# Residual plus bias moved to the head of GpSimd's turn in an eight-sequence transformer kernel

### Which function is being tuned?

```python
x = x + attn(layernorm(x))
x = x + ffn(layernorm(x))

def attn(x):
    q, k, v = (heads(x @ W + b) for W, b in ((Wq, bq), (Wk, bk), (Wv, bv)))
    q, k, v = layernorm per head of 8 channels, each with its scale and bias
    probs = softmax(q @ k.T * HD ** -0.5)
    return (probs @ v) @ Wo + bo

def ffn(x):
    return (silu(x @ wg.T) * (x @ wu.T)) @ wd.T    # weights are integers / 127
```

### What does the change do?

In `turn` of GpSimd, `residual(i - 1)` stands before the first norm's power and the squares of V, where it stood behind them. Its waits are unchanged: the load of `x_res`, and `x2_done` of the sequence before.

```diff
             def turn(i, phase):
+                if "b" in PHASES[phase]:
+                    residual(i - 1)
                 if "e" in PHASES[phase]:
                     norm_power(i + 2, mv1, ve1, rs1, mv1_done, ve1_done, rs1_done)
                 if "a" in PHASES[phase]:
                     v_squares(i + 1)
                 if "b" in PHASES[phase]:
-                    residual(i - 1)
                     norm_power(i - 1, mv2, ve2, rs2, mv2_done, ve2_done, rs2_done)
```

### Where does the old version spend its time?

How to read it: one execution, slowest core, us unless ns; L and a number is a source line. 1 busy time by engine, 2 the same in 40 slices (tenths; PEclk the granted TensorE clock), 3 DMA queues, 4 the chain that set the end, 5 groups by cost and what they waited for, 6 DMA issues and landing times.

```text
span 325.8 us, 10322 instructions
## 1 busy us (share of the span) xinstructions
PE 298.4 (92%) x4002; PEld 132.1 (41%) x4002; DVE 242.7 (75%) x631; ACT 269.2 (83%) x300; POOL 48.6 (15%) x93
## 2 busy tenths in 40 slices
PE   7887958899999999999999999999998998899996
PEld 7873321233243434343343325433432342233576
DVE  5998997298869997799859886989667663264365
ACT  3529959999988998999989998999898998999411
POOL 7610200041004100140004100410031100200020
PEclk9999998999999999999999999999999999999999
DMA  7444140235004410523024300350022303000000
GB/s 206 122 138 140 34 161 4 67 115 146 2 7 162 156 41 3 158 99 97 0 97 157 100 0 32 98 183 10 2 98 99 99 2 114 19 0 2 34 3 32
DMA packets 21716, 24.76 MB, mean 76 GB/s; under 512 B 2096, under 2 KB 17712, under 8 KB 21680
## 3 DMA queue, kind: packets, MB, share of 16 engines
q1 hardware_dynamic: 21104, 23.59, 23.1%
q10 hardware_dynamic: 576, 0.69, 0.7%
HBM read 15.36 MB, written 8.65 MB: 74 GB/s over the span
## 4 chain that ended last, share of the span: by engine, by line
PE 51%; ACT 22%; DVE 13%; issue 10%; DMA 2%; ACTq 0%; POOL 0%; SPq 0%; DVEq 0%; POOLq 0%
PE oacc L931 21%; ACT probs L784 21%; PE side L857 15%; PE scores L916 9%; PE side L850 3%; DVE v_c L1109 2%; DMA y<-in_x 2%; DVE qk_f L1224 1%; DVE qk_c L1109 1%; PE scores L1017 1%; DVE on_t L1287 1%; ACT th L750 1%; PE scores L811 1%; DVE rinv L1283 1%; PE side L1017 1%
## 5 line engine op out<-in xcount | busy, mean ns | idle before, releaser
L784 ACT ACTIVATE probs<-scores 128x1536 f32<-128x1536 f32 (+1 forms) x256 | 248.4, 1024 | 27.6 <-PE scores L916 24.1
L931 PE MATMUL oacc<-probs,vaug 128*32 128x512 f32 x1024 | 137.6, 609 | 8.7 <-DVE sums_t L1275 3.7
L916 PE MATMUL scores<-qst,kst 32*128 32x512 f16 x512 | 50.9, 388 | 9.5 <-ACT probs L784 8.2
L602 POOL TENSOR_SCALAR ve<-mv 128x4 f32<-128x4 f32 (+1 forms) x17 | 4.0, 236 | 228.9 <-DVE v_c L1109 134.6
L931 PEld LDWEIGHTS oacc<-probs,vaug 128*32 128x32 f32 x1024 | 20.4, 108 | 43.0 <-ACT probs L784 30.7
L916 PEld LDWEIGHTS scores<-qst,kst 32*128 32x128 f16 x512 | 13.0, 91 | 56.9 <-ACT probs L784 51.0
L857 PE MATMUL side<-x2T_parts,gu_parts 128*32 128x512 f16 x504 | 33.6, 379 | 0.4 <-DVE x2T_parts L1315 0.4
L857 PE MATMUL side<-wqkv,xT 128*32 128x128 f32 x736 | 27.2, 273 | 0.9 <-DMA xT<-in_xT 0.9
L857 PEld LDWEIGHTS side<-wqkv,xT 128*32 128x32 f32 x736 | 21.0, 110 | 16.8 <-issue 15.5
L857 PEld LDWEIGHTS side<-x2T_parts,gu_parts 128*32 128x32 f16 x504 | 14.0, 96 | 28.9 <-issue 10.1
L1328 DVE TENSOR_TENSOR hT<-side,ga 128x512 f32<-128x512 f32 x23 | 15.9, 690 | 11.4 <-PE side L857 11.2
(11 more groups left out here) (161 smaller groups left out, 292.1 us busy)
## 6 DMA issues: line engine op xcount, KB each, us to landing
parts_dram<-parts SPq DMA_DIRECT2D x16, 256.0 KB, 2.5
qst<-parts_dram SPq DMA_DIRECT2D x15, 256.0 KB, 2.8
kst<-parts_dram SPq DMA_DIRECT2D x15, 256.0 KB, 3.0
x_res<-in_x SPq DMA_DIRECT2D x8, 256.0 KB, 3.6
parts_dram<-parts SPq DMA_DIRECT2D x16, 128.0 KB, 2.1
x_in<-in_x SPq DMA_DIRECT2D x7, 256.0 KB, 2.9
xT<-in_xT SPq DMA_DIRECT2D x7, 256.0 KB, 2.7
out_dram<-y SPq DMA_DIRECT2D x7, 256.0 KB, 2.1
```

The source lines that it names most:

```text
L784: act.activation(out, src, ACT.Exp).then_inc(exp_done, 1)
L916: last = pe.matmul(scores[:, j if j < TRIPLE else TRIPLE + u % 2, :], kst[r, g, kt * P:(kt + 1) * P], qst[r, g, :], start=True, stop=True)
L931: last = pe.matmul(oacc[STRIP * j:STRIP * (j + 1), :], vaug[:, kt, NG * g + j, :], probs[:, kt, j, :], start=first, stop=last_of_half)
```

### What were the times without the change?

| what | value |
|---|---|
| time, median of 3 | 327.84 us (327.63 to 328.03) |
| span of the profiled execution | 325.8 us |
| busy PE, ACT, DVE | 298.4, 269.2, 242.7 us |
| busy POOL | 48.6 us (15%), 93 instructions |
| chain that ended last, by engine | PE 51%, ACT 22%, DVE 13%, issue 10% |
| the residual on POOL (L615) | 8 times, 1.27 us each |
| load of `x_res`, from issue to landing | 3.6 us median; one issue is at 147.40 us |
| DVE `x2n` (L1093), one turn | 145.80 us, 1.12 us for four |

### What happened to the run time?

About level: a run takes 0.27% more time than it did.

| | before | after |
|---|---|---|
| time, median of 8 | 327.65 us (327.45 to 328.32) | 328.81 us (328.35 to 329.53) |
| ratio, 95% interval | | 1.0027 (1.0015 to 1.0040) |
| span of the profiled execution | 325.8 us | 326.7 us |
| TensorE waits for `sums_t` in turn 0 | 3.66 us | 4.58 us |
| from `v_c` of one loop turn to that of the next | 34.94 us | 34.94 us |

The kernel became 0.27% slower, which is 0.9 us; the medians lie 1.2 us apart. The loss arises once, in turn 0, and the loop turns pass it on unchanged.

The account below looks back on a forecast made before the run. It took TensorE and ScalarE to set the pace in loop turns, and waits through VectorE in turn 0; 327.84 + 1.1 + 0.3 - 0.1 = 329.1 us, between 327.7 and 330.2.

Parts of the forecast that it names:

- in turn 0 all up to TensorE's next product shifts: Turn 0: the first residual runs under the cast, delaying cast or subtraction 1.0 to 1.27 us; plus 1.1 us.
- whether the cast or the subtraction behind it would wait: Turn 0, VectorE's work on `parts`: one of the two waits another 1.0 to 1.27 us; which one was left open.
- VectorE's new collision in the loop turns: Loop turns: the residual meets the squares of Q and K, up to 0.6 us of VectorE; plus 0.3 us in all.
- small gains at the turn heads: Heads of the loop turns: small gains, minus 0.1 us; nothing was counted for five casts 0.8 us shorter.
- The strongest way to the other side: Loop turns: VectorE's 0.8 us in five turns reaches TensorE, minus 4.0, giving 324.9 us; chance of faster 0.12.
- The two loop terms: Loop turns: plus 0.3 us for the residual meeting the squares of Q and K, minus 0.1 us at turn heads.

### Why was the prediction right about the loss and its place, and wrong about two terms?

The main cause: the first residual, which nothing holds back once it heads its turn, runs already in turn 0, the first one, against VectorE's work on `parts` (the half-precision parts of Q and K), and VectorE is on the chain there. The subtraction into `parts` takes 2.18 us where it took 1.23 us, and TensorE's wait for VectorE grows from 3.66 to 4.58 us. With the first residual moved alone the kernel took 328.79 us; with all but the first moved, 327.64 us; in the new order with the first held until VectorE had finished turn 0, 327.91 us; the kernel before took 327.86 us beside them.

- That in turn 0 all up to TensorE's next product shifts, by 1.1 us: right in its way, and a little high in its size. The extra VectorE time was 0.95 us and TensorE's extra wait 0.92 us; the spans differ by 0.9 us, and so do the times by their ratio of 1.0027. The forecast left open whether the cast or the subtraction behind it would wait. It was the subtraction: the cast got in between the two GpSimd operations.
- That VectorE's new collision in the loop turns costs perhaps 0.1 us a turn, 0.3 us in all: this step failed. The collision came as forecast, in five turns, with one square of Q and K going from 0.69 to 1.37 us in one of them, but its cost was nothing measurable: a loop turn took 34.94 us before and after, and the kernel with all but the first residual moved had a ratio of 0.9991 (0.9980 to 1.0003). The operations behind the square (`ga` and `hT`, the gate and the hidden values of the feed-forward) ran up to 0.7 us later in their turn and still came in time for TensorE. The term didn't fit itself either: 0.1 us in each of five turns is 0.5 us.
- That small gains at the turn heads give back 0.1 us: not shown either, and the forecast had no row for it. The casts in the turns became 0.69 us as forecast (1.50 us before). The strongest way to the other side, that these 0.8 us a turn reach TensorE through the second norm, didn't happen. `x2n`, the normed input of the feed-forward, started at 145.95 us where it had started at 145.80 us, in an execution that was 0.95 us behind by then: 0.8 us earlier within its turn. But TensorE came to the transposes behind it at 148.04 us, where it had come at 147.08 us, no earlier within the turn. What was gained ahead of the norm became time in which VectorE waited for other engines.
- The two loop terms, plus 0.3 and minus 0.1 us, were part of the excess. Without them the sum is 327.84 + 1.1 = 328.9 us, against a measured 328.81 us. That this is so near is luck in part: 1.1 us is 0.2 us more than the wait that TensorE gained, and half of the eight executions after had a lower mean clock of TensorE (0.989 or 0.990) and took 328.99 to 329.53 us, the other half (0.995) 328.35 to 328.63 us.

The pattern of the collision is that of two engines taking turns. In turn 0 after the change the cast into `parts` ends 0.55 us behind the squares of V, and the subtraction 1.08 us behind the residual. The Trainium skill, "SBUF — State Buffer", section "Who interferes with whom", describes the pair of SBUF ports that VectorE and GpSimd share as an exclusive lock, wanted on VectorE's side by a cast in a 2-port mode and, against a GpSimd operation that reads SBUF, by an operation with two SBUF inputs. The trace agrees with the waiting of both: 1.40 us for the cast against 0.69 us alone, and 2.18 us for the subtraction against 1.23 us. The records can't show the lock itself.

### What carries over to other kernels?

An operation moved ahead of others on an engine that is mostly idle runs as early as its waits allow, in the prologue too: work out the new time in the first turn and in the steady one separately, and ask what VectorE does then. A collision that made a VectorE operation 0.95 us longer cost 0.9 us where VectorE was on the chain; collisions that made one up to 0.7 us longer in each of five turns cost nothing measurable where it had slack. If an early place is wanted, hold the one occurrence that hurts with a wait on a later semaphore; here that took the loss away (327.91 us, against 327.86 us of the kernel before).

### What did the runs show of the hardware?

**A GpSimd operation queued right behind another kept VectorE's cast out; one behind more waits let it in.** With a memset directly behind the squares of V (the kernel before, with that write added in turn 0) the cast took 2.45 us, through both. With the residual there instead, behind two semaphore waits that were already met, the cast took 1.40 us and the residual was stretched to 1.72 us. VectorE was let in between once more, in the kernel before: near 242 us VectorE's product `on_t` (the attention output over its sums), which takes 0.42 us alone, took 1.11 us through the squares of V and ended 0.29 us behind them, and the residual queued behind those took 1.47 instead of 1.27 us. Whether the waits or the kind of operation decide this wasn't tried. The Trainium skill, "SBUF — State Buffer", section "Who interferes with whom", says that the one that issues first has the ports for the whole instruction. By the starts on record the cast was first both times, at 39.53 us against the residual's 40.34 us and at 39.58 us against the memset's 40.32 us. The stretched residual agrees with that sentence; the cast that stayed out through the memset doesn't, unless the start on record isn't the issue that counts.

**The clock after TensorE's pause moves the time by about half a microsecond.** TensorE stands idle for 3.66 us in turn 0 and afterwards gets the lower of its two clock levels (1.2 instead of 2.4 GHz) for a few microseconds, not over the same stretch in each execution. Windows of the profiled execution of the kernel before (a row gives the stretch and its length, then the busy time of PE, PEld, DVE, ACT and POOL with the count of instructions, the granted clock as a share of full speed, the DMA share and GB/s):

```profile
47.00:48.00 1.00, 0.80 (x8) 0.19 (x8) 0.93 (x4) 0.00 (x0) 0.00 (x0) 1.00 0.96 337
48.00:50.00 2.00, 2.00 (x16) 0.31 (x12) 1.88 (x4) 1.10 (x1) 0.00 (x0) 0.56 0.00 0
50.00:52.00 2.00, 2.00 (x16) 0.31 (x12) 1.81 (x6) 1.52 (x3) 0.00 (x0) 0.59 0.00 0
52.00:54.00 2.00, 1.52 (x19) 0.26 (x12) 1.93 (x5) 1.94 (x3) 0.00 (x0) 1.00 0.00 0
```

And of the kernel in the new order with the first residual held until VectorE had finished turn 0, with the same 1.23 us for VectorE's subtraction and the same pause of 3.66 us:

```profile
47.00:48.00 1.00, 0.79 (x4) 0.23 (x8) 0.93 (x4) 0.00 (x0) 0.00 (x0) 0.50 0.74 245
48.00:50.00 2.00, 2.00 (x16) 0.31 (x12) 1.89 (x4) 0.21 (x1) 0.00 (x0) 0.50 0.00 0
50.00:52.00 2.00, 2.00 (x12) 0.11 (x4) 1.80 (x6) 1.73 (x2) 0.00 (x0) 0.50 0.00 0
52.00:54.00 2.00, 2.00 (x16) 0.30 (x12) 1.93 (x5) 1.79 (x2) 0.00 (x0) 0.65 0.00 0
```

Both took up the product again at 47.2 us. The third group of scores behind it started 0.88 us later where the lower clock lasted longer; the kernel before, then the other:

```profile
52.83 0.39 PE L916 MATMUL scores<-qst,kst 32*128 32x512 f16 x4 [0.39 <-ACT probs L784]
```

```profile
53.71 0.39 PE L919 MATMUL scores<-qst,kst 32*128 32x512 f16 x4
```

That execution had a span of 326.6 us at a mean clock of 0.989, the one of the kernel before 325.8 us at 0.995. Of 35 executions of the kernel before, the 18 with a mean clock of about 0.995 had a median of 327.63 us (327.06 to 328.29) and the 17 near 0.989 one of 328.21 us (327.70 to 329.06). So one execution of each kernel can't tell a difference of 0.3%, while the rows of VectorE in turn 0 tell it at once: they lie ahead of that stretch. A median moves too with the mix of the two groups. With the first residual moved alone, the six executions at the higher mean clock had a median of 328.50 us and the six at the lower one 328.99 us, 0.9 and 0.8 us above the kernel before in the same group. With the memset, nine of ten executions were at the lower mean clock; their median of 329.06 us is 0.85 us above the 328.21 us, while the medians over all executions lie 1.2 us apart.
